# Second layer normalisation of a graph and expert kernel: row sums from the addition, squares summed on ScalarE

### What does this kernel compute?

```python
def _layernorm(x, axis=-1, eps=1e-05):
    m = jnp.mean(x, axis=axis, keepdims=True)
    v = jnp.var(x, axis=axis, keepdims=True)
    return (x - m) / jnp.sqrt(v + eps)
...
# graph attention: 80000 edges, 4 heads of 64, softmax over the edges of a node
alpha = ex / jnp.maximum(denom[edge_dst], 1e-09)
agg = jax.ops.segment_sum(alpha[:, :, None] * h[edge_src], edge_dst, num_segments=N)
return jax.nn.relu(agg).reshape(N, H * F_OUT)
...
# experts: 8 experts, top 2 by a router, hidden 512
xn = (x - mu) * jax.lax.rsqrt(var + EPS) * gamma + beta
logits = jnp.einsum('bsd,de->bse', xn, Wr) + br
top_vals, top_idx = jax.lax.top_k(logits, K)
...
x = x + _L0_gnn_ref(_layernorm(x), ...)
x = x + _L0_ffn_ref(_layernorm(x)[None], ...)[0]
```

### What does the change do?

The addition that makes x is split into one instruction per block, each of which also puts out the row sum; a small operation turns the sums into minus the mean. ScalarE squares x less the mean, block by block, with the row sum as accumulator output, into the space of `xn1`. The root and the scale are taken from that; the `bn_stats` and the six small operations after them are gone. ScalarE's order changes: the squares stand between the copies of the transposes, and all normalisations come after the last copy.

```diff
-            nodes_T(0, 5)
+            def squares(n):
+                act.wait_ge(mean_made, n + 1)
+                for b in range(*X1_SETS[n]):
+                    act.activation(xn1[:, b, :], acc[:, b, 0:HF], ACT.Square, bias=mean1[:, b:b + 1],
+                                   accum_out=tmp1[:, b:b + 1]).then_inc(x1_squared, 1)
+
+            nodes_T(0, 1)
+            squares(0)
+            nodes_T(1, 2)
+            squares(1)
+            nodes_T(2, 4)
+            squares(2)
+            nodes_T(4, 6)
+            squares(3)
             root(0)
-            nodes_T(5, 7)
+            nodes_T(6, 7)
             root(1)
             nodes_T(7, 8)
-            normalise(0)
-            nodes_T(8, 9)
             root(2)
-            nodes_T(9, NB // 2)
-            normalise(1)
-            normalise(2)
+            nodes_T(8, NB // 2)
+            act.wait_ge(x1_squared, NB)
+            for n in range(len(SETS)):
+                normalise(n)
...
-                v.scalar_tensor_tensor(x1[:, of, :], x1[:, of, :], 0.0, x_again[:, of, :], ALU.max, ALU.add)\
-                 .then_inc(x1_made, 1)
+                for b in range(lo, hi):
+                    last = v.scalar_tensor_tensor(x1[:, b, :], x1[:, b, :], 0.0, x_again[:, b, :], ALU.max, ALU.add,
+                                                  accum_out=mean1[:, b:b + 1])
+                last.then_inc(x1_made, 1)
+                v.wait_ge(x1_made, n + 1)
+                v.tensor_scalar(mean1[:, of], mean1[:, of], -1.0 / F, None, ALU.mult).then_inc(mean_made, 1)
...
-                v.wait_ge(x1_made, len(X1_SETS))
-                for b in range(lo, hi):
-                    last = v.bn_stats(st1[:, b, :], x1[:, b, :])
-                c.link(last)
-                c.link(v.tensor_tensor(mean1[:, of], st1[:, of, 1], st1[:, of, 4], ALU.add))
-                c.link(v.tensor_scalar(mean1[:, of], mean1[:, of], 0.5, None, ALU.mult))
-                c.link(v.tensor_tensor(tmp1[:, of], st1[:, of, 1], st1[:, of, 4], ALU.subtract))
-                c.link(v.tensor_tensor(tmp1[:, of], tmp1[:, of], tmp1[:, of], ALU.mult))
-                c.link(v.tensor_tensor(tmp2[:, of], st1[:, of, 2], st1[:, of, 5], ALU.add))
-                c.link(v.scalar_tensor_tensor(tmp1[:, of], tmp1[:, of], F / 4.0, tmp2[:, of],
-                                              ALU.mult, ALU.add))
+                v.wait_ge(x1_squared, hi)
                 v.tensor_scalar(tmp1[:, of], tmp1[:, of], (1.0 + EPS) / F, EPS * EPS, ALU.mult, ALU.add)\
                  .then_inc(var_ready, 1)
...
-                v.scalar_tensor_tensor(shift1[:, of], mean1[:, of], -1.0, rstd1[:, of],
-                                       ALU.mult, ALU.mult).then_inc(norm_ready, 1)
+                v.tensor_tensor(shift1[:, of], mean1[:, of], rstd1[:, of], ALU.mult).then_inc(norm_ready, 1)
```

More of the change, by code:

```diff
@@ L335, in gat_moe_kernel @@
         norm_ready, normed = sem("norm_ready"), sem("normed")
+        mean_made, x1_squared = sem("mean_made"), sem("x1_squared")
         SETS = ((0, 4), (4, 12), (12, NB))
```

### Where does the old version spend its time?

One profiled execution on the slowest core, in us unless ns is written; L12 is line 12 of the kernel. 1 busy time (PEld: TensorE's weight loads), 2 busy tenths in 40 slices (PEclk: granted clock), 3 DMA queues, 4 the chain that ended last, 5 costly groups with the idle time before them and its releaser, 6 DMA issues.

```text
span 1342.6 us, 12371 instructions
## 1 busy us (share of the span) xinstructions
PE 734.8 (55%) x3054; PEld 589.0 (44%) x3054; DVE 742.9 (55%) x1847; ACT 442.8 (33%) x1178; POOL 754.2 (56%) x801
## 2 busy tenths in 40 slices
PE   7700314544544445544344554454447574999997
PEld 5600213333433333433233343333335473899994
DVE  7502334565555646745565566456548787444443
ACT  6431122432342323414422433243235245333331
POOL 2667746666666666766666666666661002455540
PEclk9955656786776777767777766666768756999999
DMA  6353423333333333333333333333334702122216
GB/s 197 85 116 104 110 66 97 95 100 98 96 102 88 94 99 96 97 96 97 97 97 96 102 84 98 95 96 96 97 93 138 249 16 90 60 72 72 72 56 246
DMA packets 75033, 136.10 MB, mean 101 GB/s; under 512 B 21933, under 2 KB 45061, under 8 KB 74835
## 3 DMA queue, kind: packets, MB, share of 16 engines
q0 software_dynamic: 37344, 101.67, 27.9%
q1 hardware_dynamic: 37377, 33.25, 8.1%
q10 hardware_dynamic: 242, 0.39, 0.1%
HBM read 119.41 MB, written 16.48 MB: 101 GB/s over the span
## 4 chain that ended last, share of the span: by engine, by line
issue 34%; PE 17%; PEld 15%; DVE 14%; PEldq 14%; DMA 2%; another core or an unknown queue 2%; SPq 0%; DVEq 0%; POOL 0%; ACT 0%; ACTq 0%; POOLq 0%
PEld psum L687 15%; PEldq L689 14%; PE psum L779 6%; PE psum L790 6%; DVE acc L1197 2%; PE psum L729 1%; PE psum L636 1%; DMA ring<-ys_tab 1%; DVE links L1227 1%; PE psum L766 1%; DVE C L1237 1%; PE psum L720 1%; DVE ring L1102 0%; PEld psum L676 0%
## 5 line engine op out<-in xcount | busy, mean ns | idle before, releaser
L560 POOL DMA_INDIRECT ring<-h_tab,srcP x664 | 631.9, 952 | 314.7 <-issue 192.5
L687 PE MATMUL psum<-ring,shared 128*128 128x260 f32 x1328 | 441.5, 502 | 496.9 <-issue 409.2
L687 PEld LDWEIGHTS psum<-ring,shared 128*128 128x128 f32 x1328 | 331.5, 257 | 596.6 <-issue 460.2
L1197 DVE TENSOR_TENSOR acc<-acc,psum 128x260 f32 x332 | 140.4, 423 | 309.0 <-PEq L689 264.9
L894 ACT ACTIVATE shared<-iota_f,Dcol 128x128 f32<-128x128 f32 x664 | 202.3, 386 | 167.2 <-PEq L689 152.7
L1284 DVE TENSOR_TENSOR ring<-ring,psum 128x2048 f32<-128x2048 f32 x83 | 189.8, 2287 | 31.4 <-remote 21.4
L912 ACT ACTIVATE Ex<-Z 128x128 f32<-128x128 f32 x21 | 6.5, 309 | 455.8 <-issue 263.7
L570 POOL DMA_INDIRECT ring<-z_tab,ring x47 | 45.3, 964 | 131.5 <-DVE ring L1487 117.5
L899 ACT ACTIVATE shared<-shared,ones 128x1024 f32<-128x1024 f32 x83 | 95.3, 1148 | 43.8 <-remote 36.9
L1001 ACT ACTIVATE RS_all<-psum,tail_consts 128x128 f32<-128x128 f32 x188 | 59.1, 364 | 117.2 <-PE psum L779 109.7
L779 PEld LDWEIGHTS psum<-ring 128*128 128x128 f32 x752 | 91.7, 193 | 3.2 <-issue 0.8
(11 more groups left out here) (303 smaller groups left out, 698.9 us busy)
## 6 DMA issues: line engine op xcount, KB each, us to landing
ring<-h_tab,srcP POOLq DMA_INDIRECT x664
ring<-in_L_ffn_W SPq DMA_DIRECT2D x16, 512.0 KB, 10.1
ring<-ys_tab SPq DMA_DIRECT2D x3, 1024.0 KB, 8.8
h_tab<-ring SPq DMA_DIRECT2D x10, 260.0 KB
ring<-in_x SPq DMA_DIRECT2D x1, 2432.0 KB
z_tab<-ring SPq DMA_DIRECT2D x2, 1024.0 KB, 4.4
out<-acc SPq DMA_DIRECT2D x3, 512.0 KB
ed_tab<-ring SPq DMA_DIRECT2D x4, 336.0 KB
```

What stands on the lines that cost most here:

```text
L560: pool.indirect_dma_start(out=ring[:, t % RING, :], out_offset=None, in_=h_tab, in_offset=bass.IndirectOffsetOnAxis(ap=srcP[:, t:t + 1], a ...
L687: pe.matmul(sums[G_at % NSUM][:, 0:MW], dst_oh[:, n % OHB, 2 * g + r, :], ring[:, t % RING, :], start=(r == 0), stop=(r == 1))
L1197: v.tensor_tensor(a, a, sums[(n * GB + g) % NSUM][:, 0:MW], ALU.add).then_inc(flushed, 1)
```

### How long did it take before?

| | |
|---|---|
| time, median of 3 (lowest to highest) | 1345.33 us (1344.59 to 1348.3) |
| profiled execution: time, span | 1344.42 us, 1342.6 us |
| busy in the span | TensorE matmul 734.8, VectorE 742.9, ScalarE 442.8, GpSimd 754.2 us |
| new x made, first to last operation (L1349 to L1354) | 1077.92 to 1089.71 us |
| first transpose to last router matmul (L720 to L729) | 1079.39 to 1105.74 us |
| granted TensorE clock, 1079 to 1131 us | 0.50 |
| TensorE busy, 1090 to 1106 us | 15.74 of 16 us |
| ScalarE busy, 1079 to 1090 and 1090 to 1106 us | 2.39 and 10.14 us |
| load of the square root's table on ScalarE (L945) | 1.28 us |
| first gather from `z_tab` | 1131.15 us |

### What did the forecast say?

The prediction took TensorE to bound the kernel where the change acts. Waits of 0.6, 0.9 and 3.7 us, 5.2 us in all, were added to the kernel before, for a forecast of 1350.2 us, range 1347.3 to 1352.6 us.

### What happened to the run time?

About level: a run takes 0.23% more time than it did.

The changed kernel takes 1348.35 us (median of 31 runs, 1343.32 to 1350.34) beside 1345.61 us of the kernel before (31 runs, 1340.74 to 1348.3). The ratio is 1.0023, 95% interval 1.0016 to 1.003: 0.23% slower, some 3 us (the two medians differ by 2.74 us).

What follows compares the result with a forecast made beforehand.

Steps and rivals of the forecast that it cites:

- later additions: Router stage, second pair: VectorE's block-by-block addition and a small operation for the mean make it wait about 0.6 us.
- waiting for the fifth copy: Router stage: six squares (4.5 us) on ScalarE make the fifth copy late, and TensorE waits about 0.9 us.
- the statistics on VectorE cost nothing: Router stage: VectorE's statistics run beside TensorE's chain, so their removal gives nothing.
- the late seventh copy: Router stage: eight squares (6.0 us), table load (1.28 us) and root (0.2 us) make TensorE wait about 3.7 us.
- the price of a summed square: ScalarE, each 256-element block: 0.50 us pass plus 0.195 us accumulator read, taken as 0.7 to 0.8 us.
- the prediction's 4.4 us: Router stage: the seventh copy is wanted some 4.4 us after the sixth.
- strongest way to the other side: ScalarE: reads overlap, squares take 0.5 us, six fit; TensorE waits 2.3 us, kernel 1348.2 us, within 0.3% (0.32).
- The likeliest class: Whole kernel: slower by over 0.3%, chance 0.65.
- a copy may come about 1.8 us late: Router stage: ScalarE copies 0.60 us of every 2.46 us, so about 1.8 us of lateness before TensorE waits.
- the twenty normalisations at the end cost nothing: End of the stage: in one piece (10 us), they finish before ScalarE and the gather want them.
- ScalarE only copied there: Router stage before the change: ScalarE only copies the transposes, 0.60 us of every 2.46 us.

### Why was the prediction right, and which term was too large?

**The main cause.** The changed kernel is 0.23% slower (ratio 1.0023, interval 1.0016 to 1.003) because TensorE, which bounds the router stage, waits for one copy of ScalarE. Eight squares, the 1.28 us load of the square root's table and a root stand ahead of the seventh copy of the transposes. With the same 20 squares cut into groups of at most four between two copies (at most three from the third part on), and the roots moved behind the eighth copy, the stage from the first operation of the new x to the first on the logits took 28.45 us instead of 30.53 us (27.93 us in the kernel before), and the kernel measured as the kernel before, ratio 1.0 (interval 0.9989 to 1.001). Of the 2.60 us that the stage grew, 2.07 us are this late copy, and 1.52 us of those come from the table load and the root.

**The number.** The measured 1348.35 us lies in the predicted range (1347.3 to 1352.6 us), in its lower part. The prediction added three terms to the kernel before: 0.6 us for later additions, 0.9 us of waiting for the fifth copy and 3.7 us for the seventh, 5.2 us in all. The stage grew by 2.60 us, half of that.

**That the statistics on VectorE cost nothing: right.** With the statistics left out of the kernel before, and nothing put in their place but constants, the stage stayed at 27.93 us. They ran while TensorE transposed and multiplied, and VectorE waited for TensorE at the end in any case: 1.00 us before the change, 4.30 us after it. The 7.4 us of busy time that VectorE lost (742.9 to 735.5 us) turned into idle time.

**That the additions, block by block with a small operation for the mean, make the second pair 0.6 us late: right.** The second pair's transposes start 4.39 us after the first multiplication instead of 3.86 us, 0.53 us later. With all the squares in place but no copy late, the stage was longer by 0.52 us.

**That the late seventh copy is the largest term: right in kind, nearly twice too large.** The prediction had a wait of 3.7 us at the seventh copy and one of 0.9 us at the fifth. Measured were 2.07 us (1.71 us idle and a slower restart) and none at the fifth. The mis-sized step is the price of a summed square. The prediction took 0.50 us for a pass over 256 elements, from the pace of the normalisations, added the read of the accumulator, 0.195 us by its own row, and took 0.7 to 0.8 us a block. The squares start every 0.49 us. The groups of ScalarE after the change, with the normalisation that sums nothing above the square that does:

```profile
L951 ACT ACTIVATE ring<-acc,ring 128x256 f32<-128x256 f32 x20 | 9.9, 593 | 0.0
L965 ACT ACTIVATE ring<-acc,ring 128x256 f32<-128x256 f32 x20 | 9.9, 496 | 0.0
L965 ACT ACTIVATION_READ_ACCUMULATOR ring<-acc,ring 128x1 f32 x20 | 3.8, 189 | 0.0
```

Twenty of either cover 9.9 us, but not for the same reason. The normalisation reads a scale and a bias per row, the square only a bias, and its record is shorter by 0.1 us (496 beside 593 ns); no run separates the operand from the function as the reason. A normalisation starts 0.1 us before the record of the one ahead ends, which gives 0.49 us; a square without a sum would by the same overlap start every 0.40 us (an estimate from 496 ns less 0.1 us; no run has such squares). With a sum, the read starts 0.1 us before the square's record ends and the next square 0.1 us before the read ends, so that of the read's 0.19 us 0.09 us are left in the pace. The prediction was thus too high twice, by 0.1 us in the pass and by 0.1 us in the read, and rounding up to 0.75 us a block did the rest. The kernel before could have told: its summing activation over 640 elements starts at 9.88 us, its read at 10.57 us, and the next activation, not over the same shape, at 10.67 us, 0.79 us after the first start, though the two records add up to 0.99 us. A group's means can't be added up where instructions overlap; the starts in the timeline give the pace.

```profile
9.88 0.80 ACT L829 ACTIVATE ring<-psum,ring 128x640 f32<-128x640 f32 x1 [6.24 <-PE psum L607]
10.57 0.19 ACT L829 ACTIVATION_READ_ACCUMULATOR ring<-psum,ring 128x1 f32 x1
10.67 0.16 ACT L831 ACTIVATE ring<-psum 128x1 f32<-128x1 f32 x1
```

With 0.49 us a square the six of the third part take 2.95 us: the fifth copy ends at 1094.07 us, 0.63 us before the router matmuls at 1094.70 us, and nothing waits for it. For the seventh, from the start of the eight squares (1095.44 us) over 3.94 us of squares, 1.30 us for the load, the root and the copy to the router matmuls (1101.53 us) it is 6.09 us. The transposes ahead of these matmuls end at 1099.81 us, 4.37 us after the squares' start, which is the prediction's 4.4 us. The difference is the 1.71 us of waiting, and the restart, for which the prediction had no term, adds 0.37 us.

The sum of 5.2 us was thus 2.6 us too much: 1.6 us at the seventh copy, 0.9 us at the fifth, 0.1 us at the additions. (Two of its figures don't follow from its own terms: by the 4.4 us six squares of 0.75 us would have cost 0.7 us and not 0.9 us, and 5.2 us over the 1345.33 us of the kernel before is 1350.5 us and not the 1350.2 us that was forecast.) Its strongest way to the other side is what happened: squares take 0.5 us, the six fit, and only the eight and the table load make TensorE wait. It named 2.3 us for that wait and 1348.2 us for the kernel. That this stands so near the measured 1348.35 us is in part luck: its own terms give 1.7 us (4.0 + 1.28 + 0.2 + 0.6 - 4.4), and the restart brings the measured loss to 2.07 us. The likeliest class, slower by over 0.3% (0.65), did not come out; within 0.3% (0.32) did.

The prediction also said that a copy may come about 1.8 us late. That is ScalarE's idle time between two copies; what a copy may be late by is the time from its end to the matmuls that read it, 1.61 us in the kernel before (1083.53 to 1085.14 us):

```profile
1082.93 0.60 ACT L958 ACTIVATE ring<-psum 128x512 f32<-128x512 f32 x1 [1.80 <-PE psum L720]
...
1085.14 1.71 PE L729 MATMUL psum<-tail_consts,ring 128*128 128x8 f32 x8
```

**That the twenty normalisations at the end cost nothing: right.** They are the row of 9.93 us from 1107.34 us. From the first operation on the logits to the first gather from the normalised rows it is 25.30 us before (1105.85 to 1131.15 us) and 25.31 us after (1110.12 to 1135.43 us). With the squares cut it is 25.30 us as well, with the same late normalisations.

**What the table load is worth.** With the load and the roots moved behind the eighth copy, and the eight squares left in one piece, the stage fell from 30.53 to 29.01 us and TensorE's wait from 1.71 to 0.18 us. The load had been in the kernel before too, at 1090.91 us between two copies, where it cost nothing: with the roots and the first four normalisations it lay between copies that came in time, though the prediction said that ScalarE only copied there. Three quarters of the late copy, 1.52 of 2.07 us, come from where the load now stands. The Trainium skill, in "ScalarE: Activation LUTs", section "What ACT_TABLE_LOAD costs", gives about 1.28 us for the load and about 1.38 us for a drain with every switch of set. The trace agrees with the first and shows nothing of the second here: the load starts 0.01 us after the last read of the accumulator ends (1099.49 us), and the root starts at 1100.79 us, 1.30 us later.

**What stays open.** The timed ratios carry the whole change (interval 2.2 to 4.0 us) but not its smaller parts: in six profiled executions the stage's first operation lay between 1076.34 and 1079.75 us, though no code ahead of it differs, and the stretch from the first operation on the logits to the end took between 234.96 and 237.59 us. With the table load and the roots moved behind the eighth copy the ratio was 0.9994 (interval 0.9985 to 1.0003), less than the 1.0008 that its stage of 29.01 us would give. The split into parts rests on the traces.

### What carries over to other kernels?

Work that is moved to an engine with idle time still has to fit between the things that the bounding engine waits for: here ScalarE had 1.86 us free between two copies, and a copy could come 1.6 us late before TensorE waited. A piece of 2.95 us fitted, a piece of 3.9 us with a table load behind it did not, and the same work in pieces of at most four squares (2.0 us), with the load by itself, did. Before relieving an engine, look at what it waits for at the end of the stage; VectorE was waiting for TensorE, so relieving it could give nothing. And price a pair of overlapping instructions by the distance of their starts, not by the sum of their mean durations; and take that distance from the same operation with the same operands, since another operation over the same shape can have a longer record (the normalisation's 593 ns beside the square's 496 ns here).

### What did the runs show of the hardware that was not expected?

- A row sum costs about 0.09 us on ScalarE (an estimate), half of the 0.19 us of the record of its accumulator read: squares of 128x256 with a sum start every 0.49 us, where their own record of 0.496 us less the 0.1 us by which activations without a sum overlap would give 0.40 us. That normalisations of 128x256 without a sum also start every 0.49 us doesn't show a free sum, since their record is longer (0.593 us).
- On VectorE it is hidden almost whole: the additions with a sum start every 0.35 us (1080.32 and 1080.67 us for the first two), and their read has a record of 0.08 us that lies under the next addition. Without a sum an addition over 512 elements has a record of 0.69 us and one over 1,024 of 1.22 us, so one over 256 would have 0.42 us (an estimate), which is the record of the addition with a sum:

```profile
1080.32 0.42 DVE L1368 SCALAR_TENSOR_TENSOR acc<-acc,ring 128x256 f32<-128x256 f32 x1
1080.67 0.08 DVE L1368 DVE_READ_ACCUMULATOR acc<-acc,ring 128x1 f32 x1
1080.67 0.42 DVE L1368 SCALAR_TENSOR_TENSOR acc<-acc,ring 128x256 f32<-128x256 f32 x1
```

- At a granted clock of 0.50, a TensorE wait costs more than its idle time: the eight router matmuls behind it took 1.88 us in the chain instead of 1.51 us (0.37 us beside an idle time of 1.71 us), in the changed kernel and, behind a wait of only 0.18 us, with the roots moved too.
